# Row maxima of a head group computed two steps later against the exponents in an attention and mixture-of-experts kernel

**Profile.** The page is one execution under the profiler, slowest core; times in us unless marked ns, Lnnn a source line. Parts: engine busy times, 40 slices in busy tenths (PEclk is TensorE's granted clock), DMA queues, the critical chain, the costliest instruction groups (busy, mean ns, idle before and its releaser), DMA issues. The chain is left out here.

```text
span 799.7 us, 15699 instructions
## 1 busy us (share of the span) xinstructions
PE 699.4 (87%) x4617; PEld 496.5 (62%) x4617; DVE 563.8 (71%) x1597; ACT 524.4 (66%) x1078; POOL 461.6 (58%) x662
## 2 busy tenths in 40 slices
PE   4799999999999999999997797898989999999910
PEld 1455665555655556566564675687878888888800
DVE  2777778777787787777773556749887887767635
ACT  1277757667677667676776677426777778888704
POOL 5265646655656456564544756333677776886650
PEclk8799999999999999999998889989999999999965
DMA  3513214225242051321501920171666766777295
GB/s 97 112 34 80 51 38 132 62 50 130 52 125 66 20 158 35 104 72 46 143 5 59 287 98 0 44 295 29 179 171 179 196 148 189 222 181 179 27 183 133
DMA packets 58548, 88.16 MB, mean 110 GB/s; under 512 B 10832, under 2 KB 39632, under 8 KB 53488
## 3 DMA queue, kind: packets, MB, share of 16 engines
q1 hardware_dynamic: 45968, 75.30, 32.5%
q0 software_dynamic: 12512, 12.04, 9.6%
HBM read 53.61 MB, written 21.13 MB: 93 GB/s over the span
## 5 line engine op out<-in xcount | busy, mean ns | idle before, releaser
L628 ACT ACTIVATE pexp<-ps 128x512 f32<-128x512 f32 (+1 forms) x384 | 192.1, 527 | 110.1 <-PE ps L735 108.6
L853 DVE TENSOR_REDUCE rmax<-ps 128x2 f32<-128x256 f32 (+3 forms) x256 | 206.7, 820 | 67.3 <-PE ps L715 49.4
L605 POOL TENSOR_SCALAR_AFFINE_SELECT pexp<-pexp 128x256 f32<-128x256 f32 x256 | 98.6, 409 | 154.4 <-ACT pexp L628 148.3
L735 PE MATMUL ps<-qk,km 128*128 128x512 f32 (+3 forms) x512 | 165.1, 367 | 2.1 <-ACT pexp L628 2.1
L735 PEld LDWEIGHTS ps<-qk,km 128*128 128x128 f32 x512 | 90.1, 189 | 80.5 <-ACT pexp L628 59.6
L1618 DVE TENSOR_TENSOR hl<-h,hh 128x256 fp32r<-128x256 f32 (+1 forms) x180 | 90.1, 516 | 39.1 <-ACT hh L1244 36.5
L749 PE MATMUL ps<-pexp,vaug 128*32 128x512 f32 (+3 forms) x1024 | 97.0, 454 | 3.1 <-POOL pexp L605 3.0
L1130 POOL DMA_INDIRECT xg<-xd,idx x58 | 62.1, 1070 | 48.3 <-DVE idx L1593 33.0
L722 PE MATMUL ps<-km,qk 128*128 128x512 f32 (+1 forms) x256 | 84.6, 412 | 0.0
L1140 POOL DMA_INDIRECT accd<-early_sb,idx x30 | 48.3, 1609 | 29.2 <-DVE early_sb L1628 22.5
L715 PE MATMUL ps<-km,qk 128*128 128x256 f32 (+1 forms) x128 | 54.8, 428 | 0.0
(11 more groups left out here) (245 smaller groups left out, 1670.7 us busy)
## 6 DMA issues: line engine op xcount, KB each, us to landing
w_more<-wd SPq DMA_DIRECT2D x15, 1026.5 KB, 5.3
w_own<-wd SPq DMA_DIRECT2D x14, 1026.5 KB, 5.4
qk<-den SPq DMA_DIRECT2D x96, 128.0 KB, 2.4
wd<-w_own SPq DMA_DIRECT2D x8, 1024.0 KB, 6.4
w_stage<-w SPq DMA_DIRECT2D x18, 256.0 KB, 6.3
dense_w<-wd SPq DMA_DIRECT2D x2, 1026.5 KB, 5.9
xq<-xT SPq DMA_DIRECT2D x8, 256.0 KB, 3.1
xv<-xT SPq DMA_DIRECT2D x8, 256.0 KB, 2.9
```

The lines of the kernel that those rows point to most:

```text
L605: nc.gpsimd.affine_select(out=blk, in_=blk, compare_op=ALU.is_ge, fill=0.0, base=0, pattern=[[0, 2], [1, P]], channel_multiplier=-1).then_ ...
L628: nc.scalar.activation(pexp[:, g % 2, u, first:first + width], ps[:, 3 + k, 0:width], ACT.Exp, scale=SCALE).then_inc(b_exp, 1)
L735: last = nc.tensor.matmul(ps[:, 3 + k, at:at + S - P * i], km[:, g, u, P * i:P * (i + 1)], qk[:, g, P * i:S], start=(at == 0), stop=True, ...
L853: nc.vector.tensor_reduce(rmax[:, g % 2, i, 2 * jp:2 * jp + 2], scores, AX.X, ALU.max).then_inc(a_max, 1)
```

**Timings so far.**

- time, median of 3 runs: 798.04 us (793.87 to 799.09)
- profiled execution: its own time: 801.43 us
- its span in the profile: 799.7 us
- granted TensorE clock, mean: 0.956 of full
- busy: TensorE (PE) / VectorE (DVE) / ScalarE (ACT) / GpSimd (POOL): 699.4 / 563.8 / 524.4 / 461.6 us

**Computes.**

```python
q = split_heads(x @ Wq.T); k = split_heads(x @ Wk.T); v = split_heads(x @ Wv.T)
q = _apply_rope(q, cos, sin); k = _apply_rope(k, cos, sin)
scores = jnp.einsum('bhqd,bhkd->bhqk', q, k) / jnp.sqrt(jnp.float32(D_K))
scores = jnp.where(causal, scores, jnp.float32(-1000000000.0))
probs = jax.nn.softmax(scores, axis=-1)
attn = jnp.einsum('bhqk,bhkd->bhqd', probs, v)
attn = attn.transpose(0, 2, 1, 3).reshape(b, s, D_MODEL)
return attn @ Wo.T
...
x = _layernorm(x + _L0_attn_ref(x, ...))
x = _layernorm(x + _L0_ffn_ref(x, ...))
```

**Patch.** A constant `LATER = 2` shifts `maxima_of` by two steps, for TensorE and VectorE alike. The unit of step s, half k is now the one that stood at step s-2. VectorE splits the maxima at the third step of each group instead of the first. The transposes of the split maxima, and ScalarE's copies of them, move to half steps (2,1), (6,1), (10,1) and (14,1) from (1,1), (4,1), (9,1) and (12,1); `ot3` and `at` move by a half step each, and `m0` now comes behind `xt` in the shared bank. The exponents, the projections and the steps at which `km` is made stay where they are.

```diff
--- before.py
+++ after.py
@@ -73,6 +73,7 @@
          ("tile", NQ), ("minus_w", NQ), ("slot", NQ * KC), ("spare", KC), ("expert", NE), ("rest", NE), ("chunk", 2))
 
 MAX_ORDER = (0, 3, 1, 2)
+LATER = 2
 
 
 
@@ -86,9 +87,9 @@
 SUM_AT, HI_AT, LO_AT = ((3, 1), (10, 0)), ((1, 0), (1, 1)), ((2, 0), (2, 1))
 
 MISC_USERS = (
-    ("proj0", 2, (0, 1)), ("proj1", 2, (1, 0)), ("m1", 0, (1, 1)), ("v", 0, (3, 1)), ("m2", 0, (4, 1)),
-    ("ot0", -1, (5, 0)), ("ot1", -1, (5, 1)), ("ot2", -1, (6, 0)), ("ot3", -1, (6, 1)), ("at", -1, (7, 0)),
-    ("proj2", 2, (8, 0)), ("wo", -1, (8, 1)), ("proj3", 2, (9, 0)), ("m3", 0, (9, 1)), ("m0", 1, (12, 1)), ("xt", -1, (14, 0)),
+    ("proj0", 2, (0, 1)), ("proj1", 2, (1, 0)), ("m1", 0, (2, 1)), ("v", 0, (3, 1)),
+    ("ot0", -1, (5, 0)), ("ot1", -1, (5, 1)), ("ot2", -1, (6, 0)), ("m2", 0, (6, 1)), ("ot3", -1, (7, 0)), ("at", -1, (7, 1)),
+    ("proj2", 2, (8, 0)), ("wo", -1, (8, 1)), ("proj3", 2, (9, 0)), ("m3", 0, (10, 1)), ("xt", -1, (14, 0)), ("m0", 1, (14, 1)),
     ("lg", -1, (15, 0)))
 MISC_AT = {name: at for name, _, at in MISC_USERS}
 V_AT, AT_AT, WO_AT, XT_AT, LG_AT = (MISC_AT[k] for k in ("v", "at", "wo", "xt", "lg"))
@@ -119,10 +120,10 @@
 
 def maxima_of(t, s, k):
 
-    if (which := group_after(t, s // 4, 2)) is None:
+    if (which := group_after(t, (s - LATER) // 4, 2)) is None:
         return None
     lag, g = which
-    jp, order = divmod(2 * (s % 4) + k, NC)
+    jp, order = divmod(2 * ((s - LATER) % 4) + k, NC)
     return lag, g, jp, MAX_ORDER[order], 8 * g + 4 * jp + order
 
 
@@ -903,7 +904,7 @@
 
             def body(t):
                 for s in range(16):
-                    if s % 4 == 0:
+                    if s % 4 == LATER:
                         split_maxima(t, s // 4, 1)
                     for k in range(2):
                         maxima(t, s, k)
```

**Estimate beforehand.** The prediction took TensorE to bound attention once exponents run; from 798.0 us it took 3 us for the fill and added 0.5 us for VectorE and `m0`, giving 795.5 us, range 789 to 800.

**Effect.** The kernel now needs 2.2% more time.

The changed kernel takes 815.94 us (median; 814.79 to 816.18, 4 runs), the kernel before 798.21 us beside it. The ratio is 1.0222, with a 95% interval of 1.0200 to 1.0244. The profiled execution took 816.18 us, with a span of 814.4 us and a mean granted clock of 0.946.

The account below looks back on a forecast made before the run.

Parts of the forecast that it names:

- the worst way it saw: Attention: m0 behind xt and m2 behind ot2 each stall TensorE about 0.5 us in seven batches, 7 us against 3: 802 us.
- VectorE's part and `m0`'s wait: Attention: VectorE splitting maxima in the step that makes km and emptying ot2, plus m0's new place, cost 0.5 us together.
- The fill wins 3 us: Before the exponents: third projection fits into the km wait (up to 1.9 us), four units leave; together 3 us won.
- TensorE's work of the four units: Units leaving the fill, some 4 us: about 69% returns at attention's end, so about 1.3 us of idle goes.
- `m0` behind `xt`: Shared bank, which ScalarE empties with two copies: m0's new place may cost a few tenths of a microsecond a batch.
- `m2` behind `ot2`: Shared bank in attention: in the rival case, stalls TensorE by about 0.5 us in seven batches.
- TensorE bounds attention: Between 120 and 440 us TensorE is busy 304.11 of 320 us; only its idle time, about 16 us, can change.

**Why the prediction was wrong.**

The prediction was 795.5 us, with 802 us as the worst way it saw; the kernel took 815.94 us against 798.21.

**The main cause.** The split of one group's maxima (`m3`) moved from step 8 to step 10, where GpSimd runs two long instructions on SBUF data, a rope sum of 1.28 us and a multiply of 1.04. VectorE's two tiny instructions of the split, a cast and a subtraction, are held there until GpSimd is through: in five of the eight batches they take 1.02 and 0.92 us, where at step 8 they took 0.17 to 0.37 and 0.22 to 0.28. TensorE, which bounds attention, waits 1.64 to 1.69 us for them. With both GpSimd instructions taken away from step 10, and VectorE doing the multiply itself, the two tiny ones took 0.17 and 0.18 us and the kernel took 804.38 us, a ratio of 1.0084 instead of 1.0222.

By the ends of the exponents in the traces that gives back 8.0 of the 16.3 us lost in attention: 1.5 before the first value projection and 6.5 in the batches. Not all of it is step 10 of the batches: the same edit freed the split of `m0` at step 14 (its cast took 0.22 us instead of 0.80) and VectorE's multiply for `km` in the fill (0.48 instead of 1.39). By the times it gives back more (11.6 us), since the experts' part was 4.4 us shorter in that execution (802.0 - 442.4 us against 814.4 - 450.4). That part's code is the same in all kernels here, and it took 359.6 to 365.7 us in their traces; why it varies is open.

**Not the one wait.** With GpSimd's two instructions half a step later the split was fast, but the tiny VectorE operations that start the norm's reciprocal root (its guess) were held instead, 1.26 and 0.92 us, and the time stayed at 815.60 us. With the transposes of `m3` half a step later they had no wait, but the maxima had, and the time stayed at 814.83 us. By these runs, what counted was that VectorE lost 1.6 to 1.8 us at steps 10 and 11, not which of its instructions lost them.

**The clock behind it.** In four of the five batches with the long wait the granted clock fell just behind it. Busy us in stretches of 2 us of the changed kernel (PE second, granted clock third from the end):

```profile
...
174.00:176.00 2.00, 0.38 (x4) 0.41 (x4) 1.93 (x4) 0.53 (x2) 1.44 (x2) 1.00 0.00 0
...
178.00:180.00 2.00, 2.00 (x16) 1.28 (x14) 1.85 (x6) 1.56 (x4) 0.78 (x4) 0.50 0.00 0
...
182.00:184.00 2.00, 2.00 (x15) 0.85 (x13) 1.23 (x1) 0.80 (x3) 1.01 (x5) 1.00 0.84 195
...
```

TensorE was busy 0.38 us of 174 to 176; at 178 to 180 it was granted 0.50, which is 1.2 GHz, and at 182 the full 2.4 GHz again. The fourth batch shows the price, from the same columns, for the kernel before, the changed one, and the one with nothing held at step 10:

```profile
...
200.31:252.81 52.50, 50.47 (x361) 30.53 (x361) 40.09 (x80) 35.52 (x73) 30.53 (x62) 1.00 0.30 80
...
```

```profile
...
203.78:258.80 55.02, 51.52 (x361) 31.73 (x361) 40.56 (x80) 35.79 (x72) 30.37 (x62) 0.97 0.29 77
...
```

```profile
...
200.60:254.14 53.54, 50.54 (x361) 30.72 (x361) 38.65 (x81) 35.67 (x72) 29.82 (x62) 1.00 0.30 79
...
```

The batch grew by 2.52 us: TensorE's idle time by 1.47 us (2.03 to 3.50), its busy time by 1.05 us for the same work at a mean grant of 0.97. With nothing held at step 10 the busy time is back at 50.54. The dip isn't the whole cause: with the guess held instead of the split, a batch took 54.85 us at a full grant.

**Which instructions are held.** In the changed kernel one multiply of GpSimd lets a reduction out of PSUM through at its usual 0.42 us, and beside it the multiply for `km`, 0.48 us alone, takes 0.80:

```profile
...
212.59 1.04 POOL L563 TENSOR_TENSOR km<-qk,late_sb 128x512 fp32r<-128x512 f32 x1
212.77 0.42 DVE L854 TENSOR_REDUCE rmax<-ps 128x2 f32<-128x256 f32 x1
...
213.11 0.80 DVE L877 TENSOR_SCALAR km<-qk,late_sb 128x512 fp32r<-128x512 f32 x1
...
```

The Trainium skill, "SBUF — State Buffer", section "Who interferes with whom", says that VectorE and GpSimd share one pair of SBUF ports as an exclusive lock, that casts, `tensor_scalar` and instructions with two SBUF inputs can want it, and that a `tensor_reduce` never does. By that rule the cast and the subtraction of the split, and the guess's `tensor_scalar`, could be held by GpSimd and the maxima's reductions could not; the traces agree, with 1.02, 0.92 and 1.26 us against 0.42.

Point by point:

- *VectorE's part and `m0`'s wait were put at 0.5 us together.* This is the step that failed: TensorE's waits for the split alone came to 11.7 us, against 0.7 before. The step took the split as work of a fixed length and read VectorE's room from the waits of before (2.7 and 6.2 us). In these traces the length of such a VectorE instruction depends on what GpSimd does beside it, and the prediction doesn't look at GpSimd's queue. The trace of the kernel before had the sign: VectorE's multiply for `km` took 1.31 us beside the same rope sum of GpSimd, and 0.48 us where GpSimd was idle; 27 of its 32 executions took 0.80 us or more.
- *The fill wins 3 us.* Right in direction, half in size: 1.53 us. The fourth projection came ahead of the first unit of the maxima as well as the third, that unit started 2.9 us later, and TensorE ran at half the clock from 35 to 40 us. With nothing held at step 10 the exponents started at 36.97 us, 2.8 earlier than before; there the granted clock of this stretch was 0.74. With the new bank order alone, the maxima at their old steps, they started at 38.71 us, at a granted clock of 1.00. So part of the size is where the dips of the clock fell, and no run separates it.
- *TensorE's work of the four units, about 69% of 4 us, returns at the end.* It did: from the last value projection to the last exponents' products it is 33.37 us instead of 30.89, 2.5 us more. That alone is more than the 1.53 us won in the fill.
- *`m0` behind `xt` costs tenths of a microsecond.* Right: 0.30 to 0.70 us in each of six batches. With the new bank order alone the kernel took 800.50 us, a ratio of 1.0012 (0.9999 to 1.0025).
- *`m2` behind `ot2` may stall TensorE.* It waits 2.7 us in all, and `ot3`, which had waited 2.7, no longer does. The next user, `at`, waits 1.7 us in all, which it didn't before.
- *TensorE bounds attention, so the time is its idle time.* Right as a frame, but its busy time isn't fixed: it rose by 1.05 us in a batch with a dip of the clock.

What stays open: with nothing held at step 10 the exponents still end 8.4 us later than before. Read from the traces, 2.5 us of it are the end, and the rest is spread over the batches, less what the fill won. The fourth batch is 1.04 us longer than before; in it TensorE waits 0.81 us for a reduction queued behind the norm, 0.37 us for `m0` and 0.35 us for a mask. With the new bank order alone it is 0.62 us longer, with the first two of these waits (0.74 and 0.37 us). So part of the rest belongs to the order in the bank and not to the later maxima; how much of the whole, no run shows.

**What to carry to other kernels.**

Before a VectorE instruction with SBUF operands is moved in time, look at what GpSimd runs at the new place, and compare the mean length of the VectorE lines around with their shortest (in the kernel before, the multiply for `km`: 0.93 us on average, 0.48 at the shortest). An instruction of 0.17 us took 1.02 us here. Two small instructions that depend on each other can be caught twice, by two GpSimd instructions in a row. The share of busy time doesn't tell the room at one step: VectorE was busy 71% of the span before the change, and yet in the changed kernel 1.59 us held at one step became 1.69 us of waiting for TensorE.

**What the runs showed of the hardware.**

When the first held VectorE instruction ended, GpSimd's next one was already running (174.41 us, before the cast's end at 174.48), and held the second one too; GpSimd itself took its usual 1.28 and 1.04 us. Waits of TensorE of 1.69 us (three batches) and 1.64 us (one) were followed by a dip to half the clock; a wait of 1.64 us in a fifth batch was not, nor was one of 1.81 us with the guess held instead of the split.
